# Vision tower kernel on eight cores: reciprocals of attention in a bank of their own, spread by GpSimd, and the order table of attention rewritten

## The chip, the cores and the metric

The kernel runs on all 8 cores of one Trainium2 chip, each core with 4 of the 32 images. TensorE (PE in the profile) multiplies, VectorE (DVE), ScalarE (ACT) and GpSimd (POOL) do elementwise work, SyncE (SP) issues most DMAs. The metric is the device time of the slowest core in microseconds (us). Times of a profiled execution are counted from the start of that core's span.

## The reference

For each image, a sum of exponentials gives 128 tokens of width 1024, to which a class token is added in front. Then one transformer block:

```python
h = L0_tok_ref(log_dt, Lambda, x, 1024)                       # (32, 128, 1024)
h = concatenate([cls_tok, h], axis=1)                         # 129 tokens
h = h + attn(layernorm(h), wq, wk, wv, wo)
h = h + ffn(layernorm(h), bases, alphas)

# attn: 32 heads of 32, 8 key/value heads, rotary positions, causal softmax
scores = einsum('bhqd,bhkd->bhqk', q, k) / sqrt(32)
attn = softmax(where(allowed, scores, NEG), axis=-1)
out = einsum('bhqk,bhkd->bhqd', attn, v) @ wo.T
# ffn: one product with W_q = sum_k alphas_k * bases_k, where bases are -1 or 1
```

With 129 tokens the chunk selection of the reference allows all that the causal mask allows.

## The kernel before, in words

`prelude` computes the tokens and the quantized weights. `transformer` does the rest, and it is what the change touches. Its work is a list of steps that `schedule` (L729) returns; each engine walks the whole list, in its own function, and issues for each step the instructions that are its part. So the list alone sets the order on every engine, and nothing is reordered at run time. Semaphores between the engines do the waiting.

Products are done in three passes, with each operand split into a high part that TensorE takes at its faster rate (`wh`, `th`) and the rest (`wl`, `tl`). Weights come in 14 panels of 256 columns: panel 0 values, 1 keys, 2 to 5 queries, 6 to 9 output projection, 10 to 13 the last product. `split n` is ScalarE's copy of panel n into its high part (L1041), `low n` the subtraction that gives the low part, on VectorE for panels up to 8 (L1162), on GpSimd from 9 (L996). SyncE loads panel n when panel n - 2 is done with its buffer: when `low` of it has run, and for output panels also `sums` of it, three GpSimd additions over the heads of a group for the class token (L1011). `oc p` is the class token's output product for panel p (L1308).

Query block i (`q i`, i = 0 to 7) is a product of 24 matmuls (L1241), VectorE's two instructions (L1140, L1141) and GpSimd's rope, two instructions that end in `QT` (L1021, L1024).

Attention runs in 8 units. A unit (b, kb) is image b and half kb of the heads, 16 heads of 128 queries by 128 keys, in four quarters j of 4 heads. `UNIT` lists them. In the double loop at the end of `schedule`, the outer index u is called a unit step here, the inner j its slot. Unit u goes through:

- `sc u j`: TensorE's scores into bank `pS` (L1335, blocks 4 kb to 4 kb + 3 of `QT` must be roped), VectorE's mask addition into `pr` (L1183) and reduction to `top` (L1187).
- `ex u j`: ScalarE's exponentials with their sums (L1078), and with j = 3 the class token's (`ecls`, L1084).
- `t u j`: TensorE turns the quarter into bank `pT` (L1346), ScalarE copies it to `pt` (L1090).
- `pv u`: TensorE's product with the values into a bank `pO`, two of them in turn (L1355).
- `on u`: VectorE adds the class token's share to the sums (`ecls`, L1193) and takes the reciprocal (`rec`, L1195).
- `rb u`: ScalarE spreads the 16 reciprocals of a row over 512 columns (`recb`, written as `last_tokens`, L1061).
- `a u`: TensorE turns the spread reciprocals (L1278) into an item bank; ScalarE copies `pO` to `ob` (L1051); VectorE multiplies the bank with `ob` (L1199).
- `al u`: ScalarE writes the high part of the attended values (L1067), VectorE the low part `tl` (L1171).

`o p b half` adds panel p's part of the output projection of image b, from the heads of one half: 12 matmuls (L1241) and VectorE's addition to `x` (L1226). It waits for `al` of that unit. `ms b` and `m b` are the statistics of the second normalization (L1113 to L1118, and `rstd` on GpSimd, L988) and the normalized rows (L1130). `y b half` turns them (L1272), ScalarE and VectorE write high and low part (L1045, L1174). `f p b` is the last product, 24 matmuls, followed by its store. Tile 4 is the class token (CLS).

Steps whose name is in `ITEMS` are items: each takes the next bank in turn (`banks_of`, L779). Within attention there are only two item banks, `pI0` and `pI1`, outside it four. TensorE may write an item only when VectorE has taken the item that had the bank before.

The fill table in `schedule` puts items and other steps at (u, j) beside the unit's own steps. The lines that set the place of `a`, `al`, `on` and `rb` before:

```python
            if u >= 2 and j < 2:
                s += [("a", u - 2) if j == 0 else ("al", u - 2)]
            s += fill.get((u, j), [])
            if u >= 1 and j == 2:
                s += [("on", u - 1)]
            if u >= 1 and j == 3:
                s += [("rb", u - 1)]
```

## Time and profile before

| What | Value |
|---|---|
| Runs before | 361.49 us median of 3 (361.44 to 371.28) |
| Profiled execution, its own time | 361.1 us |
| Its span, slowest core (core 7) | 359.3 us |
| Spans of the other cores | 353.1 to 358.3 us |
| TensorE busy | 282.3 us, 79% |
| VectorE busy | 217.3 us, 60% |
| ScalarE busy | 169.3 us, 47% |
| GpSimd busy | 151.1 us, 42% |
| Mean granted TensorE clock, core 7 | 0.900 |

The span is the time from the first to the last instruction of a core. Busy is the time in which an engine runs an instruction; matmul ends are modelled. The granted clock is a share of full speed, 1.00 is 2.4 GHz and 0.50 is 1.2 GHz. In a row of the timeline the bracket at the end is how long the engine was idle before the row and which engine's instruction ended the wait.

### The profile page before, as it was taken

What the parts mean: (1) busy time and instruction counts of PE and PEld (TensorE: products, weight loads), DVE (VectorE), ACT (ScalarE), POOL (GpSimd) and SP (SyncE); (2) the same over time, 40 slices, a digit from 0 to 9 for tenths busy, and PEclk for the clock granted to TensorE, in tenths of its full rate; (3) what the DMA queues carried; (4) which work ended last, traced back from release to release, by engine and by line L of the source; (5) the groups of instructions that cost most, each with busy time, mean ns of one, the idle gap of its engine ahead of it and who ended that gap; (6) DMA issues with size and microseconds to landing.
All of it is one profiled execution on the core that took longest, in us unless ns stands there. A gap on an engine that the chain in (4) does not pass through costs nothing.

```text
span 359.3 us, 7644 instructions; the slowest of 8 cores (353.1 to 359.3 us)
## 1 busy us (share of the span) xinstructions
PE 282.3 (79%) x3084; PEld 251.5 (70%) x3084; DVE 217.3 (60%) x365; ACT 169.3 (47%) x454; POOL 151.1 (42%) x104
## 2 busy tenths in 40 slices
PE   0444419666399999979997489879788899799996
...
GB/s 208 338 120 169 368 258 46 256 240 133 144 244 0 192 280 229 5 117 33 87 2 117 51 67 1 3 0 2 2 2 2 0 42 77 148 19 58 47 44 46
DMA packets 17203, 37.66 MB, mean 105 GB/s; under 512 B 9840, under 2 KB 12432, under 8 KB 13840
## 3 DMA queue, kind: packets, MB, share of 16 engines
...
q14 instruction: 10, 0.08, 0.1%
...
## 4 chain that ended last, share of the span: by engine, by line
PE 51%; DVE 10%; issue 5%; POOL 3%; ACT 2%; DVEq 0%; ACTq 0%
PE pI L1241 25%; PE pT L1241 13%; PE pS L1335 4%; DVE pr L1183 3%; PE pS L1241 3%; PE pT L1346 2%; PE pO L1355 1%; DVE xn L1130 1%; ACT pr L1078 1%; POOL rs L1021 1%; DVE ob L1199 1%; PE pI L1308 1%; POOL wsum L1011 1%; PE pI L1272 1%; DVE ecls L1193 1%
## 5 line engine op out<-in xcount | busy, mean ns | idle before, releaser
L1078 ACT ACTIVATE pr<-pr,top 128x128 f32<-128x128 f32 x128 | 49.5, 392 | 11.3 <-DVE top L1187 11.3
L669 PE MATMUL pW<-pick,base 128*128 128x32 bf16 x768 | 21.5, 185 | 25.9 <-POOL pick L361 13.8
L1021 POOL TENSOR_TENSOR rs<-rs,rope 128x512 f32<-128x512 f32 x10 | 22.7, 2275 | 40.7 <-DVE KT L1145 27.0
L669 PEld LDWEIGHTS pW<-pick,base 128*128 128x128 bf16 x768 | 20.8, 102 | 26.5 <-POOL pick L361 13.8
L690 PE MATMUL pW<-work 128*64 128x64 f32 x512 | 21.9, 253 | 20.0 <-DVE work L649 10.2
L1241 PE MATMUL pI<-w,th 128*128 128x256 f32 x176 | 33.6, 290 | 3.7 <-DVE ob L1199 3.7
L1241 PE MATMUL pI<-wh,th 128*128 128x256 f32 x100 | 30.2, 302 | 6.8 <-DVE tl L1171 4.0
L690 PEld LDWEIGHTS pW<-work 128*64 128x64 f32 x512 | 20.3, 166 | 21.4 <-issue 14.9
L988 POOL TENSOR_TENSOR rstd<-mv,minus_half 128x1 f32<-128x1 f32 (+1 forms) x7 | 3.9, 552 | 66.6 <-DVE mv L1118 66.6
L1241 PEld LDWEIGHTS pI<-w,th 128*128 128x128 f32 x176 | 27.2, 191 | 4.7 <-DVE ob L1199 4.3
L1226 DVE TENSOR_TENSOR x<-pI,x 128x256 f32<-128x256 f32 x37 | 15.4, 416 | 24.1 <-PE pI L1241 23.9
L1090 ACT ACTIVATE pt<-pT 128x512 f32<-128x512 f32 x32 | 18.9, 591 | 22.8 <-PE pT L1346 22.8
L1241 PE MATMUL pI<-wl,th 128*128 128x256 f32 x100 | 28.8, 288 | 0.0
L1241 PE MATMUL pI<-wh,tl 128*128 128x256 f32 x100 | 28.8, 288 | 0.0
L1241 PEld LDWEIGHTS pI<-wh,th 128*128 128x128 f32 x100 | 19.5, 195 | 9.0 <-issue 5.4
L1241 PE MATMUL pI<-w,tl 128*128 128x256 f32 x88 | 24.9, 282 | 0.0
L1183 DVE TENSOR_TENSOR pr<-pS,mask 128x512 f32<-128x512 f32 x32 | 21.9, 683 | 4.9 <-PE pS L1335 4.8
L1078 ACT ACTIVATION_READ_ACCUMULATOR pr<-pr,top 128x1 f32 x128 | 24.3, 190 | 0.0
L1187 DVE TENSOR_REDUCE top<-pr 128x4 f32<-128x516 f32 x32 | 22.1, 691 | 1.1
L1335 PE MATMUL pS<-KT,QT 32*128 32x128 f32 x256 | 19.5, 292 | 3.1 <-POOL QT L1024 3.1
L1041 ACT ACTIVATE w<-stage 128x2048 fp32r<-128x2048 f32 x5 | 9.6, 1915 | 26.2 <-PE pI L1241 17.8
L1241 PE MATMUL pI<-th,w 128*128 128x512 f32 x64 | 21.9, 414 | 0.0
...
## 6 DMA issues: line engine op xcount, KB each, us to landing
stage<-in_panels SPq DMA_DIRECT2D x10, 1024.0 KB, 5.7
base<-in_bases POOLq DMA_DIRECT2D x8, 1024.0 KB, 9.4
wf<-wfs SPq DMA_DIRECT2D x4, 1024.0 KB, 9.2
stage<-wf SPq DMA_DIRECT2D x4, 1024.0 KB, 6.1
...
```

Of the source, the lines that this page charges most:

```text
L669: last = nc.tensor.matmul(pW[n % 2 if n < LATE else 1][:, i, OB * b:OB * (b + 1)], base[n % NBASE][:, b, P * i:P * (i + 1)], pick[:, NPART ...
L690: last = nc.tensor.matmul(pK[i % 2][64 * r:64 * r + NB * NA, q * NBT:(q + 1) * NBT], G[u][:, h * NB * NA:(h + 1) * NB * NA], b[u][:, h * N ...
L1021: nc.gpsimd.tensor_tensor(both(rs[r % 2][:]), both(rs[r % 2][:]), sin, ALU.mult).then_inc(sin_done, 1)
L1041: nc.scalar.activation(wh[place_of(n)].rearrange("p i n -> p (i n)"), stage[n % 2][:], ACT.Copy).then_inc(split_high, 1)
L1078: last = nc.scalar.activation(v, v, ACT.Exp, scale=-1.0, bias=top[par][:, 4 * j + m:4 * j + m + 1], accum_out=sums[par][:, 4 * j + m:4 * j ...
L1090: nc.scalar.activation(pt[j][:], pT[j % 2][:], ACT.Copy).then_inc(pt_copied, 1)
L1183: V_.tensor_tensor(v, four(pS[j % 2]), mask[:].unsqueeze(1).broadcast_to([P, 4, T]), ALU.add).then_inc(masked, 1)
L1187: V_.tensor_reduce(tops(top[par], j), with_zero(pr[par], j), AX.X, ALU.min).then_inc(top_ready, 1)
L1226: V_.tensor_tensor(res, bank[:, 0:PW], res, ALU.add).then_inc(item_taken, 1)
L1241: last = nc.tensor.matmul(out, lhs(a, i), rhs(b, i), start=(i == blocks.start and k == 0), stop=(i == blocks.stop - 1 and k == 2))
L1335: last = nc.tensor.matmul(pS[r][:, m * T:(m + 1) * T], QT[rows, 4 * kb + m, tile_cols(b)], KT[rows, kb, tile_cols(b)], start=True, stop=True)
L1346: last = nc.tensor.transpose(pT[j % 2][:, m * T:(m + 1) * T], pr[u % 2][:, c:c + T], ident[:])
```

## The change

The turned reciprocals get a bank of their own, `pR`; the second `pO` goes, and `a` is no item any more. `rb` becomes a copy on GpSimd. Of the division, ScalarE now copies `pR` to `ob` (in step `a`), and a new step `am` on VectorE multiplies `ob` with `pO`. `al` is now ScalarE's high part alone, and VectorE's low part is a step of its own, `tl`, one slot later, behind the slot's scores. `on` and `rb` move from slots 2 and 3 to slot 1, `a` from slot 0 of the step after next to slot 3 of the next step. The units run in another order, (2, 0) ahead of (0, 1). In the fill table `sums 6` and `sums 7` come later, `oc`, `q`, `o` and `y` steps lie in other slots, `split 10` and `low 10` move from (8, 1) to (8, 0). Behind attention `f 0 0` moves ahead of `o 0 3 1`, and `f 1 0` ahead of `y 3 1`.

```diff
-UNIT = [(0, 0), (1, 0), (0, 1), (1, 1)] + [(b, kb) for b in range(2, NB) for kb in range(2)]
+UNIT = [(0, 0), (1, 0), (2, 0), (0, 1), (1, 1), (2, 1), (3, 0), (3, 1)]
-ITEMS = ("x", "cv", "cvt", "ck", "ckt", "v", "k", "q", "a", "o", "oc", "y", "f", "fc")
+ITEMS = ("x", "cv", "cvt", "ck", "ckt", "v", "k", "q", "o", "oc", "y", "f", "fc")
...
-    s += [("q", 0), ("low", 5), ("q", 1), ("split", 6), ("q", 2), ("sums", 6), ("low", 6), ("q", 3)]
-    s += [("split", 7), ("q", 4), ("sums", 7), ("low", 7)]
+    s += [("q", 0), ("low", 5), ("q", 1), ("split", 6), ("q", 2), ("low", 6), ("q", 3)]
+    s += [("split", 7), ("q", 4), ("sums", 6), ("low", 7)]
...
-        (8, 0): [("o", 1, 2, 1)], (8, 1): [("o", 2, 2, 1), ("split", 10), ("low", 10)],
+        (8, 0): o(2, 1, 1) + [("split", 10), ("low", 10)] + y(1)[:1], (8, 1): o(2, 1, 2) + y(1)[1:], (8, 2): o(2, 1, 3) + [("ms", 2)],
...
-            if u >= 2 and j < 2:
-                s += [("a", u - 2) if j == 0 else ("al", u - 2)]
+            if u >= 2 and j in (1, 2):
+                s += [("am", u - 2), ("al", u - 2)] if j == 1 else [("tl", u - 2)]
+            if u >= 1 and j == 1:
+                s += [("on", u - 1), ("rb", u - 1)]
+            if u >= 1 and j == 3:
+                s += [("a", u - 1)]
             s += fill.get((u, j), [])
-            if u >= 1 and j == 2:
-                s += [("on", u - 1)]
-            if u >= 1 and j == 3:
-                s += [("rb", u - 1)]
...
-        pO = [ctx.enter_context(nc.psum_tensor(f"pO{k}", [P, 4 * T], F32)) for k in range(2)]
+        pO = ctx.enter_context(nc.psum_tensor("pO", [P, 4 * T], F32))
+        pR = ctx.enter_context(nc.psum_tensor("pR", [P, 4 * T], F32))
...
+                elif kind == "rb":
+                    u = step[1]
+                    pool.wait_ge(on_done, u + 1)
+
+                    if u >= 1:
+                        pool.wait_ge(spread_turned, u)
...
+                    nc.gpsimd.tensor_copy(recb.rearrange("p (m j d) -> p m j d", m=4, j=4),
+                                          rec[u % 2][:].rearrange("p (j m) -> p m j", m=4).unsqueeze(3)
+                                          .broadcast_to([P, 4, 4, HD])).then_inc(spread, 1)
...
                 elif kind == "a":
                     u = step[1]
-                    act.wait_ge(pv_done, u + 1)
+                    act.wait_ge(spread_turned, u + 1)
 
                     need(act, attended, u)
-                    nc.scalar.activation(ob[:], pO[u % 2][:], ACT.Copy).then_inc(o_copied, 1)
...
+                    nc.scalar.activation(ob[:], pR[:], ACT.Copy).then_inc(spread_copied, 1)
                 elif kind == "al":
                     kb = UNIT[step[1]][1]
-                    act.wait_ge(item_taken, ITEM["a", step[1]] + 1)
+                    act.wait_ge(divided, step[1] + 1)
...
-                elif kind == "a":
-                    dve.wait_ge(item_ready, number + 1)
-                    dve.wait_ge(o_copied, step[1] + 1)
-                    V_.tensor_tensor(ob[:], bank[:], ob[:], ALU.mult).then_inc(item_taken, 1)
+                elif kind == "am":
+                    dve.wait_ge(spread_copied, step[1] + 1)
+                    dve.wait_ge(pv_done, step[1] + 1)
+                    V_.tensor_tensor(ob[:], pO[:], ob[:], ALU.mult).then_inc(divided, 1)
...
+                elif kind == "a":
+                    u = step[1]
+                    pe.wait_ge(spread, u + 1)
+
+                    need(pe, spread_copied, u)
+                    for m in range(4):
+                        last = nc.tensor.transpose(pR[:, m * T:(m + 1) * T], recb[:, m * T:(m + 1) * T], ident[:])
+                    last.then_inc(spread_turned, 1)
```

GpSimd's queue between query block 2 and query block 5, before (`rs` and `QT` are the rope of a block, `wsum` the sums of a panel):

```order
L1024 TENSOR_TENSOR QT<-QT,rs0 128x512
L1011 TENSOR_TENSOR wsum0<-stage0 128x512
L1011 TENSOR_TENSOR wsum0<-wsum0,stage0 128x512 x2
L1021 TENSOR_TENSOR rs1<-rs1,rope 128x512
L1024 TENSOR_TENSOR QT<-QT,rs1 128x512
L1021 TENSOR_TENSOR rs0<-rs0,rope 128x512
L1024 TENSOR_TENSOR QT<-QT,rs0 128x512
L1011 TENSOR_TENSOR wsum1<-stage1 128x512
```

The same queue of GpSimd after the change, from the end of query block 2's rope:

```order
L1041 TENSOR_TENSOR QT<-QT,rs0 128x512
L1038 TENSOR_TENSOR rs1<-rs1,rope 128x512
L1041 TENSOR_TENSOR QT<-QT,rs1 128x512
L1038 TENSOR_TENSOR rs0<-rs0,rope 128x512
L1041 TENSOR_TENSOR QT<-QT,rs0 128x512
L1016 TENSOR_TENSOR wsum0<-stage0 128x512
L1016 TENSOR_TENSOR wsum0<-wsum0,stage0 128x512 x2
```

The sums of panel 6 now stand behind the ropes of blocks 3 and 4.

VectorE's order in a plain unit step (step 4), before (`ob` is the division, `tl` the low part, `x` an addition of `o`, `ecls` and `rec` are `on`):

```order
L1187 TENSOR_REDUCE top<-pr 128x4
L1199 TENSOR_TENSOR ob<-pI,ob 128x512
L1226 TENSOR_TENSOR x<-pI,x 128x256
L1171 SCALAR_TENSOR_TENSOR tl<-ob,vcol,th 128x4x128
L1226 TENSOR_TENSOR x<-pI,x 128x256
L1183 TENSOR_TENSOR pr<-pS,mask 128x4x128
L1187 TENSOR_REDUCE top<-pr 128x4
L1183 TENSOR_TENSOR pr<-pS,mask 128x4x128
L1187 TENSOR_REDUCE top<-pr 128x4
L1226 TENSOR_TENSOR x<-pI,x 128x256
```

VectorE's order in the same unit step after the change:

```order
L1236 TENSOR_TENSOR x<-pI,x 128x256
L1209 TENSOR_TENSOR ob<-pO,ob 128x512
L1203 TENSOR_TENSOR ecls<-sums,ecls 128x16
L1205 RECIPROCAL rec<-ecls 128x16
L1236 TENSOR_TENSOR x<-pI,x 128x256
L1193 TENSOR_TENSOR pr<-pS,mask 128x4x128
L1197 TENSOR_REDUCE top<-pr 128x4
L1193 TENSOR_TENSOR pr<-pS,mask 128x4x128
L1197 TENSOR_REDUCE top<-pr 128x4
L1181 SCALAR_TENSOR_TENSOR tl<-ob,vcol,th 128x4x128
L1236 TENSOR_TENSOR x<-pI,x 128x256
```

`ecls` and `rec` now stand ahead of the second pair of scores, and `tl` behind it.

GpSimd's queue around panel 10, before (`after_queries` is `low 10`, `wl` is `low 11`, `rstd` belongs to `ms`):

```order
L988 TENSOR_TENSOR rstd<-mv,minus_half 128x1 x2
L996 TENSOR_TENSOR after_queries<-stage,after_queries 128x2048
L988 TENSOR_TENSOR rstd<-mv,minus_half 128x1
L996 TENSOR_TENSOR wl<-stage,wh 128x2048
L988 TENSOR_TENSOR rstd<-mv,minus_half 128x1
```

GpSimd's queue there after the change (the copies into `last_tokens` are `rb 5`, `rb 6` and `rb 7`):

```order
L1027 COPY last_tokens<-rec 128x512 x2
L993 TENSOR_TENSOR rstd<-mv,minus_half 128x1
L1027 COPY last_tokens<-rec 128x512
L993 TENSOR_TENSOR rstd<-mv,minus_half 128x1
L1001 TENSOR_TENSOR after_queries<-stage,after_queries 128x2048
L1027 COPY last_tokens<-rec 128x512
L993 TENSOR_TENSOR rstd<-mv,minus_half 128x1
L1001 TENSOR_TENSOR wl<-stage,wh 128x2048
```

`rb 7` stands directly behind `low 10`.

## Rows read from the trace of the kernel before

**Rows 1.** Busy time by stretch: start:end, length, five engines, PEclk, DMA share, GB/s.

```profile
157.93:170.69 12.76, 10.93 (x45) 7.75 (x44) 6.79 (x9) 3.19 (x16) 10.06 (x7) 0.73 0.35 106
178.34:209.77 31.43, 24.05 (x167) 17.74 (x165) 22.17 (x34) 20.97 (x79) 19.17 (x11) 0.84 0.19 67
209.77:281.40 71.63, 62.33 (x561) 52.20 (x561) 50.90 (x100) 53.50 (x206) 1.65 (x3) 1.00 0.01 2
281.40:297.40 16.00, 14.44 (x121) 13.05 (x118) 8.71 (x17) 8.66 (x19) 5.10 (x2) 1.00 0.13 49
```

**Rows 2.** Timeline of TensorE's scores, core 7, then core 6, then core 5.

```profile
159.76 1.93 PE L1335 MATMUL pS<-KT,QT 32*128 32x128 f32 x16 [1.83 <-POOL QT L1024]
160.74 1.16 PE L1335 MATMUL pS<-KT,QT 32*128 32x128 f32 x16 [1.82 <-POOL QT L1024]
170.09 1.16 PE L1335 MATMUL pS<-KT,QT 32*128 32x128 f32 x16
156.95 1.16 PE L1335 MATMUL pS<-KT,QT 32*128 32x128 f32 x16 [1.83 <-POOL QT L1024]
164.69 1.16 PE L1335 MATMUL pS<-KT,QT 32*128 32x128 f32 x16
```

**Rows 3.** Timeline of GpSimd, 147 to 204 us: start, length, line, operation.

```profile
153.09 1.30 POOL L1011 TENSOR_TENSOR wsum<-stage 128x512 f32<-128x512 f32 x1
154.47 2.65 POOL L1011 TENSOR_TENSOR wsum<-wsum,stage 128x512 f32<-128x512 f32 x2
...
158.44 1.27 POOL L1024 TENSOR_TENSOR QT<-QT,rs 128x512 f32<-128x512 f32 x1
159.67 3.32 POOL L1021 TENSOR_TENSOR rs<-rs,rope 128x512 f32<-128x512 f32 x1
```

**Rows 4.** Busy time of 160 to 167 us, columns as in rows 1.

```profile
160.00:167.00 7.00, 7.00 (x29) 4.75 (x28) 4.75 (x6) 3.19 (x16) 6.78 (x4) 0.51 0.19 80
```

**Rows 5.** Timeline of all engines, 176 to 226 us, at the first output product.

```profile
198.81 4.51 POOL L996 TENSOR_TENSOR w<-stage,w 128x2048 fp32r<-128x2048 f32 x1 [2.77 <-ACT w L1041]
...
201.40 2.47 DVE L1171 SCALAR_TENSOR_TENSOR tl<-ob,vcol,th 128x512 fp32r<-128x512 f32 x1 [3.67 <-ACT th L1067]
...
204.01 0.55 PE L1241 MATMUL pI<-wh,th 128*128 128x256 f32 x1 [4.03 <-DVE tl L1171]
```

**Rows 6.** Chain that ended last, 209 to 225 us, unit step 3.

```profile
210.91 0.68 DVE pr L1183
...
213.54 0.69 DVE ob L1199
...
214.28 1.70 PE pI L1241 x12
...
217.94 1.63 PE pI L1241 x12
219.57 0.44 PE pT L1346 x4
...
224.54 0.68 DVE pr L1183
```

**Rows 7.** Timeline of all engines, 278 to 328 us, unit step 8.

```profile
285.64 0.50 PE L1241 MATMUL pI<-w,th 128*128 128x256 f32 x2 [1.29 <-DVE ob L1199]
...
286.38 0.75 DVE L1171 SCALAR_TENSOR_TENSOR tl<-ob,vcol,th 128x512 fp32r<-128x512 f32 x1 [0.46 <-ACT th L1067]
...
288.23 4.59 POOL L996 TENSOR_TENSOR after_queries<-stage,after_queries 128x2048 fp32r<-128x2048 f32 x1 [21.64 <-ACT after_queries L1041]
...
289.70 1.29 DVE L1113 BATCH_NORM_STATS2 stats<-x 128x6 f32<-128x512 f32 x2
...
291.34 1.51 DVE L1193 TENSOR_TENSOR ecls<-sums,ecls 128x16 f32<-128x16 f32 x1
```

**Rows 8.** A group of the page, a DMA issue of it, and core 6's span.

```profile
L988 POOL TENSOR_TENSOR rstd<-mv,minus_half 128x1 f32<-128x1 f32 (+1 forms) x7 | 3.9, 552 | 66.6 <-DVE mv L1118 66.6
...
stage<-in_panels SPq DMA_DIRECT2D x10, 1024.0 KB, 5.7
...
core 6: 358.3 us, clock 0.900
```

More of the change, by code:

```diff
@@ L744, in schedule @@
     s += [("low", 4), ("split", 5)]
-    s += [("q", 0), ("low", 5), ("q", 1), ("split", 6), ("q", 2), ("sums", 6), ("low", 6), ("q", 3)]
-    s += [("split", 7), ("q", 4), ("sums", 7), ("low", 7)]
+    s += [("q", 0), ("low", 5), ("q", 1), ("split", 6), ("q", 2), ("low", 6), ("q", 3)]
+    s += [("split", 7), ("q", 4), ("sums", 6), ("low", 7)]
+    o = lambda b, half, *panels: [("o", p, b, half) for p in panels]
     fill = {
-        (0, 0): [("oc", 0)], (0, 1): [("q", 5)], (0, 2): [("split", 8), ("oc", 1)], (0, 3): [("q", 6), ("sums", 8)],
-        (1, 1): [("q", 7), ("low", 8)], (1, 3): [("oc", 2)], (2, 0): [("sums", 9), ("split", 9)], (2, 2): [("low", 9)],
-        (2, 3): [("o", 0, 0, 0), ("oc", 3), ("ms", CLS)],
-        (3, 0): [("o", 1, 0, 0), ("o", 2, 0, 0), ("m", CLS)], (3, 2): [("o", 3, 0, 0)], (3, 3): [("o", 0, 1, 0)],
-        (4, 0): [("o", 1, 1, 0)], (4, 1): [("o", 2, 1, 0)], (4, 2): [("o", 3, 1, 0)] + y(CLS)[:1], (4, 3): [("o", 0, 0, 1)],
-        (5, 0): [("o", 1, 0, 1)] + y(CLS)[1:], (5, 1): [("o", 2, 0, 1)], (5, 2): [("o", 3, 0, 1), ("ms", 0)],
-        (5, 3): [("m", 0), ("o", 0, 1, 1)], (6, 0): [("o", 1, 1, 1)], (6, 1): y(0)[:1] + [("o", 2, 1, 1)],
-        (6, 2): y(0)[1:] + [("o", 3, 1, 1), ("ms", 1)], (6, 3): [("m", 1), ("o", 0, 2, 0)], (7, 0): [("o", 1, 2, 0)],
-        (7, 1): y(1)[:1] + [("o", 2, 2, 0)], (7, 2): y(1)[1:] + [("o", 3, 2, 0)], (7, 3): [("o", 0, 2, 1)],
-        (8, 0): [("o", 1, 2, 1)], (8, 1): [("o", 2, 2, 1), ("split", 10), ("low", 10)],
-        (8, 2): [("o", 3, 2, 1), ("ms", 2)], (8, 3): [("o", 0, 3, 0)],
@@ new lines, in schedule @@
+        (0, 0): [("q", 5)], (0, 2): [("q", 6), ("sums", 7)], (0, 3): [("split", 8)], (1, 0): [("low", 8)],
+        (1, 1): [("q", 7)], (1, 3): [("oc", 0), ("sums", 8)], (2, 0): [("split", 9), ("oc", 1)], (2, 1): [("low", 9)],
+        (2, 3): o(0, 0, 0) + [("oc", 2), ("sums", 9)],
+        (3, 0): o(0, 0, 1), (3, 1): o(0, 0, 2), (3, 2): o(0, 0, 3), (3, 3): o(1, 0, 0),
+        (4, 0): o(1, 0, 1), (4, 1): o(1, 0, 2), (4, 2): o(1, 0, 3), (4, 3): [("oc", 3)] + o(2, 0, 0),
+        (5, 0): o(2, 0, 1) + [("ms", CLS)], (5, 1): o(2, 0, 2) + [("m", CLS)], (5, 2): o(2, 0, 3), (5, 3): y(CLS) + o(0, 1, 0),
@@ L1164, in _ @@
                                      ALU.subtract).then_inc(split_low, 1)
-                elif kind in ("x", "y", "al"):
+                elif kind in ("x", "y", "tl"):
+                    if kind == "tl":
+                        step = ("al", step[1])
                     dve.wait_ge(high_ready, HIGHS[step] + 1)
@@ L1273, in item @@
                                                    xn[NORMS[norm] % 2][0:rows, c:c + P], ident[0:rows, 0:rows])
-                elif kind == "a":
-                    u = step[1]
-                    pe.wait_ge(spread, u + 1)
-                    for m in range(4):
-                        last = nc.tensor.transpose(bank[:, m * T:(m + 1) * T], recb[:, m * T:(m + 1) * T], ident[:])
                 elif kind in ("cv", "ck"):
```

37 lines of the change are left out of this document (19 added, 18 removed).

## The prediction

> **What bounds the kernel now.** I read the table of busy time first, then the busy time by stretches, then the timeline at each place where TensorE stands still, and the chain of waits for one unit step. TensorE leads the table of busy time and is the bound nearly everywhere; what an order can give back is its idle time, and the time at its lower clock that follows some of it. Four stretches matter [rows 1]. From 157.93 to 170.69 us (first scores and query block 5) TensorE is idle 1.8 us and its granted clock is 0.73 on average. From 178.34 to 209.77 it is idle 7.4 us at 0.84. From 209.77 to 281.40 (unit steps 3 to 7 of the table in `schedule`) it is idle 9.3 us at the full clock. From 281.40 to 297.40 (step 8 to the last product of tile 3's first half) it is idle 1.6 us. What follows keeps its order apart from one product, `f 0 0`, that moves ahead of `o 0 3 1`; the table has as many products ahead of `y 3 0` as before, and I cost it at nothing.
>
> In a plain step the chain is: scores done at 210.91, two mask additions and two reductions on VectorE, then the division `ob`, and only then the next product, since the turned reciprocals stand in the item bank that it wants [rows 6]. TensorE waits about 1.3 us there, once a step (1.29 in step 8 [rows 7]). The profiled execution took 361.1 us (span 359.3 and 1.8 around it), and the median of the three runs is 361.49, so 0.4 is added at the end.
>
> **The start of attention.** `sums 6`, three GpSimd additions, moves behind query block 4. In the trace they run from 153.09 to 157.12, and the rope of block 3 ends at 159.71; the first scores wait 1.83 us for it [rows 2, 3]. Four microseconds earlier it is ready at 155.7, before TensorE wants it at 157.93. So the wait goes, and what is late next is TensorE itself. After the wait the granted clock was 0.51 for 7.0 us on core 7, the level of 1.2 GHz [rows 4]; core 5 had its scores in 1.16 instead of 1.93 after an equal wait [rows 2]. The half clock costs 7.0 x 0.49 = 3.4. Together 5.2 us on core 7. The price of the half clock is not the same on all cores: from the first scores to the second pair core 7 needed 10.93 us (159.76 to 170.69), core 6 9.35, core 5 7.74 [rows 2]. So the same wait was followed by a loss of 3.2, 1.6 or nothing, and for a half clock that this trace doesn't show I take the middle, 1.6, with 0 and 3.3 as its ends.
>
> It isn't kept whole. The panel 8 load waits for `sums 6`, which now ends near 168.1: block 4's rope starts at 159.4 beside VectorE's `low 7` and takes 3.3, as in the trace, its second half 1.3, the sums 4.0 [rows 3]. With 5.7 us for the load [rows 8], ScalarE's `split 8` (1.9) ends near 175.7 instead of being ready early, and behind it in ScalarE's order stand the copy of `t 0 0` and the last exponentials of unit 0. TensorE has block 7 (5.5 us) to cover that. Then `on 0` is ready near 180.5, held a little by `sums 7`; its spread is behind `sums 7` on GpSimd and ends near 182.9, 2.1 us after TensorE wants to turn it. `a 0`, `oc 0`, `pv 0`, `t 1 0` and the scores of unit 2 follow, `on 1` near 191 to 193, `rb 1` 1.3 more, and then, behind it on GpSimd, `low 9`. In the trace `low 9` took 4.51, and VectorE's `tl` of unit 0, issued at 201.40, lasted 2.47 instead of the 0.75 of a later one [rows 7]: it ended 0.5 after `low 9` did. The first output product began at 204.01 [rows 5]. After the change `tl 0` is again inside `low 9`, which ends near 196.5 to 199. The product begins at 197.2 if TensorE stays at the full clock, at 199.6 if it doesn't. The gone wait for query block 7 (unit 2 is now (2, 0)) is in this. So at step 3 core 7 is 4.4 to 6.8 us ahead, 5.6 in the middle. Core 6, 1.0 us shorter [rows 8], lost 1.6 less to the half clock and gains that much less, so it is then 0.6 behind core 7, and the slowest core gains 5.0: **-5.0**.
>
> **Steps 3 to 7.** The reciprocals now have a bank of their own and are turned a step earlier, so the wait for `ob` is gone: -1.3 a step. What is late next is `tl`, moved behind the second pair of scores: VectorE needs 2.63 us for the two additions and reductions, 0.75 for `tl`, 0.1 of latency, 3.5 in all; TensorE has one product (1.63), four turnings (0.44) and `a` (0.5, an estimate from the four turnings) to put beside it, 2.6 [rows 6, 7]. The wait is 0.9. A plain step took 13.63 (210.91 to 224.54, where the next scores are done); less the 1.3 of the wait and 0.3 of what restarting cost (1.70 for a product after a wait, and a gap of 0.1) 12.0 are left, and 12.0 + 0.9 = 12.9. Step 4 has `oc 3` ahead of the product, wait 0.4. Step 5 is worse. VectorE carries the class token's statistics (the same three instructions took from 289.70 to 291.34 for a tile [rows 7], and with what lies between them I take 1.8) and `xn` (0.8) ahead of the second scores. Counted from the end of the first scores, VectorE's order is: scores to 2.7, an addition 3.15, statistics 4.95, `am` 5.65, `on` 6.2, an addition 6.6, `xn` 7.4, scores 10.2, `tl` 10.95, the addition of `o 3 2 0` 11.4. TensorE's is: product 1.5, turnings 1.9, product 3.4, turnings 3.8, scores 4.9, product 6.5, turnings 7.0, `a` (its spread ready at 7.5) 8.1, `y 4 0` 8.5. `y 4 1` takes the bank of `o 3 2 0`: a wait of 3.0. In step 7 `m 0` and `y 0 0` delay VectorE alike; `o 0 2 1` waits 1.65. Waits: 0.9 + 0.4 + 3.0 + 0.9 + 1.65 = 6.85. Work: 62.33 (busy before) - 0.9 (two turnings of tile 1 go to step 8) + 0.5 (`oc 3` comes) = 61.9. Sum 68.8 against 71.63: **-2.8**. The copy `rb` leaves ScalarE, which was busy 53.50 of these 71.63 us [rows 1], so that is worth nothing. The 3.0 us wait in step 5 is longer than the 1.83 that was followed by a half clock: **+1.6**, its ends 0 and 3.3.
>
> The spread on GpSimd has no row. From below, a GpSimd instruction on one column takes 0.55 [rows 8]; from above, one of 512 columns with two inputs takes 1.3 alone and 3.3 beside VectorE [rows 3, 5]. I take 1.3, the nearest row alone; `on` ends 5.3 to 6.2 after the scores and `a` is wanted at 7.7, so up to 1.4 costs nothing. The Trainium skill (GPSIMD Engine Reference, Key points) says elementwise work is about twice as fast on VectorE. The trace agrees (1.3 against VectorE's 0.69 [rows 6]), and by that rule the spread is an estimated 1.4, which leaves the sum alone.
>
> **Step 8.** `split 10` and `low 10` move from slot 1 to slot 0, ahead of `am 6`, `on 7` and `rb 7`. Before, `low 10` ran from 6.8 to 11.4 us into the step; `ecls` of `on 7`, 16 columns, came late in it, took 1.51 and ended with it [rows 7]. Now `split 10` runs from 3.0 to 4.9 (behind the copy of `t 7 0` and the exponentials) and `low 10` from 4.95 to 9.55. `y 1 0`'s high part follows `split 10`, so VectorE's low part ends at 6.2; TensorE (turnings 0.6, product 2.1, `y 1 0` 2.5, turnings 3.0, product 4.5) wants that bank for `y 1 1` and waits 1.7. `am 6` ends at 6.9, and `ecls` is then held to the end of `low 10`. Behind it stands the addition of `o 2 2 1`, 10.4, whose bank `o 3 2 1` wants at 7.1: a wait of 3.35. `rb 7` is behind `low 10` too, ready by 11.3, before it is wanted. Then the rest in order, each as long as in the chain: five products, the turnings of `t 7 3` and `a 7`, and `pv 7`, 9.4 together. The last ends at 19.9 against 16.0: **+3.9**. The half clock after 5 us idle out of 10: **+1.6**, its ends as above. Not at all held: +0.9. The Trainium skill (GPSIMD Engine Reference, Specifications) says that GpSimd shares its SBUF interfaces with VectorE and contends with VectorE instructions that have two SBUF inputs. The trace agrees for `ecls` and `tl`; the statistics beside `low 10`, with one input, took their 1.29 unheld [rows 7].
>
> Sum: -5.0 - 2.8 + 1.6 + 3.9 + 1.6 = -0.7. 361.1 - 0.7 + 0.4 = 360.8.
>
> **The rivals.** (1) *The holds and the lower clock don't come*, the clean gain of the separate bank: -6.8 - 2.8 + 0.9 = -8.7, 352.8. For it: core 5 kept its clock after 1.8 us [rows 2]. Against it: `ecls` and `tl` each ended with or just behind GpSimd's instruction. (2) *The spread becomes the bound*, the slower side: if it takes 3.3, as a rope beside VectorE, `rb` ends at 9.5 in a step, `a` at 10.1, and each of five steps is 1.7 longer; -0.7 + 8.5 = +7.8, 369.3. It decides from a spread of about 1.4 to 2.4 us. Against it: at that moment VectorE works from PSUM. (3) *The start gives 1.8 only* (the late panel 8 eats the rest) and both half clocks come whole: -1.8 - 2.8 + 3.3 + 3.9 + 3.3 = +5.9, 367.4.
>
> **How the numbers follow.** Forecast (own range 356.5 to 365.5) 0.60; rival 1 0.21; rival 2 0.10; rival 3 0.09. A measurement of this kernel tells 2% from no change, 354.3 to 368.7 here. Faster: nearly all of rival 1, 0.20; slower: most of rival 2, 0.08; same: the rest, 0.72. The range of eight in ten takes most of rival 1 and of rival 3: 353 to 367.
>
> **What would show it.** Right: the first scores follow query block 4 with no wait; the first output product begins 4 to 7 us earlier; in plain steps TensorE waits about 0.9 us for `tl` and never for `ob`; a wait of some 3 us before `y 4 1`; an `ecls` of about 2.7 us in step 8 with `o 3 2 1` waiting behind it. Wrong: copies on GpSimd longer than 1.4 us, `a` waiting for the spread in steps 3 to 7, a step of 12.5 us or less, or step 8 no longer than before.

## The result, and the profile after

| | Before | After |
|---|---|---|
| Median | 361.47 us of 4 runs | 357.05 us of 4 runs (356.02 to 357.62) |
| Profiled execution | 361.1 us | 357.62 us |
| Its span, slowest core | 359.3 us (core 7) | 355.8 us (core 4) |
| Other cores | 353.1 to 358.3 us | 350.5 to 354.5 us |

The ratio is 0.989, with a 95% interval of 0.986 to 0.991: 1.1% faster, and a difference that lies within the 2%. The forecast was 360.8 with a range of 353 to 367. Here and below, ratios leave out executions in which one half of the chip ran slower at a lower clock, while medians are over all executions.

The cores begin attention at different times (query block 4 ended between 153.9 and 158.7 us on the eight cores after, between 154.4 and 158.9 before), so I compare stretches that are counted from the end of query block 4, each a mean over the eight cores of the profiled execution. "Start" goes to the first scores of unit step 3, "steps 3 to 7" to the start of `pv 6`, and the rest to the last matmul. The first scores of steps 4 to 7 divide the middle.

| us | Start | Steps 3 to 7 | `pv 6` to the end | Sum |
|---|---|---|---|---|
| Before | 50.5 (48.4 to 51.8) | 70.7 | 75.6 (74.7 to 76.2) | 196.8 |
| After | 44.7 (44.4 to 45.0) | 69.3 | 80.0 (79.9 to 80.2) | 193.9 |
| Difference | -5.8 | -1.4 | +4.4 | -2.9 |

The busy time by stretches of the changed kernel, core 4, columns as in [rows 1]:

```profile
158.66:171.00 12.34, 12.34 (x76) 10.10 (x77) 9.99 (x15) 4.85 (x24) 10.57 (x7) 1.00 0.10 25
203.68:274.00 70.32, 63.23 (x557) 52.50 (x558) 49.96 (x100) 49.70 (x199) 4.71 (x8) 0.98 0.02 8
274.00:295.30 21.30, 16.79 (x122) 15.38 (x123) 12.26 (x20) 8.61 (x19) 5.67 (x3) 0.84 0.16 50
183.00:203.68 20.68, 15.23 (x102) 9.29 (x100) 12.64 (x19) 13.43 (x49) 15.34 (x10) 0.83 0.38 132
240.00:250.00 10.00, 8.08 (x59) 5.63 (x60) 4.14 (x9) 4.29 (x19) 0.00 (x0) 0.83 0.00 0
```

Behind query block 4 TensorE is now busy without a break at the full clock, where before it was idle 1.8 of 12.76 us and had 0.73 [rows 1]. Steps 3 to 7 take 70.3 instead of 71.6 us. Step 8, counted as in [rows 1], takes 21.3 instead of 16.0 us: 4.5 idle and a clock of 0.84.

The timeline of TensorE, core 4, only rows with a bracket (idle before, and what ended it), from the end of unit 0's scores to the end of step 8, and then the wait for `xn 3`; two shorter waits at 190.57 and 191.75 (0.35 and 0.55) are left out:

```profile
182.79 0.66 PE L1359 MATMUL pR<-ident,last_tokens 128*128 128x128 f32 x4 [0.93 <-POOL last_tokens L1027]
...
196.86 0.55 PE L1251 MATMUL pI<-wh,th 128*128 128x256 f32 x1 [4.46 <-DVE tl L1181]
...
213.37 0.36 PE L1251 MATMUL pI<-wh,th 128*128 128x256 f32 x1 [1.07 <-DVE tl L1181]
...
226.53 0.39 PE L1251 MATMUL pI<-wh,th 128*128 128x256 f32 x1 [0.33 <-DVE x L1236]
...
241.50 0.43 PE L1282 MATMUL pI<-ident,xn 32*128 32x32 f32 x4 [2.71 <-DVE x L1236]
242.35 0.39 PE L1251 MATMUL pI<-wh,th 128*128 128x256 f32 x1 [0.42 <-DVE cl L1184]
...
256.83 0.36 PE L1251 MATMUL pI<-wh,th 128*128 128x256 f32 x1 [1.07 <-DVE tl L1181]
...
265.14 0.63 PE L1282 MATMUL pI<-ident,xn 128*128 128x128 f32 x4 [0.48 <-DVE xn L1138]
...
271.25 0.39 PE L1251 MATMUL pI<-wh,th 128*128 128x256 f32 x1 [1.03 <-DVE x L1236]
...
279.87 0.66 PE L1282 MATMUL pI<-ident,xn 128*128 128x128 f32 x4 [1.61 <-DVE tl L1184]
...
283.86 0.80 PE L1251 MATMUL pI<-w,th 128*128 128x256 f32 x2 [2.90 <-DVE x L1236]
...
312.86 0.63 PE L1282 MATMUL pT<-ident,xn 128*128 128x128 f32 x4 [2.33 <-DVE xn L1138]
```

No row names `ob` any more, and in steps 3 to 7 none names the spread (`last_tokens`). The first output product, at 204.01 on core 7 before [rows 5], begins at 196.86 on core 4 and at 196.15 on core 7. The plain steps 3 and 6 wait 1.07 for `tl`, and the wait ahead of `y 4 1` in step 5 is 2.71.

The timeline of VectorE, then of GpSimd, in step 8 of the same core; [rows 7] has the stretch before:

```profile
279.12 0.69 DVE L1184 TENSOR_TENSOR tl<-pI,th 128x512 fp32r<-128x512 f32 x1 [2.70 <-ACT th L1062]
279.73 0.68 DVE L1209 TENSOR_TENSOR ob<-pO,ob 128x512 f32<-128x512 f32 x1
280.33 2.91 DVE L1203 TENSOR_TENSOR ecls<-sums,ecls 128x16 f32<-128x16 f32 x1
283.28 0.25 DVE L1205 RECIPROCAL rec<-ecls 128x16 f32<-128x16 f32 x1
283.45 0.36 DVE L1236 TENSOR_TENSOR x<-pI,x 128x256 f32<-128x256 f32 x1
```

```profile
278.69 4.51 POOL L1001 TENSOR_TENSOR after_queries<-stage,after_queries 128x2048 fp32r<-128x2048 f32 x1 [5.11 <-ACT after_queries L1058]
283.59 0.61 POOL L1027 COPY last_tokens<-rec 128x512 f32<-128x512 f32 x1 [0.39 <-DVE rec L1205]
```

`ecls` has 16 columns. It began inside `low 10`, took 2.91 us and ended with it; the addition that frees the bank of the next product stood behind it, and TensorE waited 2.90 us, until 283.86. The wait of 1.61 ahead of `y 1 1` has another source: VectorE's low part of `y 1 0` waited 2.70 us for ScalarE's high part, which stands behind `split 10`.

### The profile page after: what moved, and what is told of

It reads as the page before. It is cut to its first block, busy times and chain, and to the rows that moved or that the text cites. A ratio compares the mean times of both kernels' runs of the same rounds, so it can differ in the third digit from the quotient of the medians.

```text
span 355.8 us, 7645 instructions; the slowest of 8 cores (350.5 to 355.8 us)
## 1 busy us (share of the span) xinstructions
PE 281.1 (79%) x3084; PEld 250.5 (70%) x3084; DVE 219.3 (62%) x365; ACT 165.0 (46%) x446; POOL 156.2 (44%) x112
## 4 chain that ended last, share of the span: by engine, by line
PE 53%; DVE 10%; issue 4%; POOL 3%; ACT 2%; DVEq 0%; POOLq 0%; ACTq 0%
PE pI L1251 26%; PE pT L1251 12%; PE pS L1340 3%; DVE pr L1193 3%; PE pS L1251 3%; PE pO L1368 3%; PE pT L1351 2%; DVE tl L1181 2%; DVE xn L1138 2%; POOL wsum L1016 2%; DVE ecls L1203 1%; PE pT L1282 1%; PE pI L1313 1%; DVE x L1236 1%; DVE ob L1209 1%
## 5 line engine op out<-in xcount | busy, mean ns | idle before, releaser
L1251 PE MATMUL pI<-w,th 128*128 128x256 f32 x176 | 34.8, 297 | 2.9 <-DVE x L1236 2.9
L1038 POOL TENSOR_TENSOR rs<-rs,rope 128x512 f32<-128x512 f32 x10 | 20.7, 2074 | 36.7 <-DVE KT L1153 27.1
L690 PEld LDWEIGHTS pW<-work 128*64 128x64 f32 x512 | 19.3, 157 | 19.8 <-issue 14.7
L1251 PE MATMUL pI<-wh,th 128*128 128x256 f32 x84 | 25.5, 304 | 8.4 <-DVE tl L1181 6.6
L1027 POOL COPY last_tokens<-rec 128x512 f32<-128x512 f32 x8 | 4.9, 612 | 45.0 <-DVE rec L1205 45.0
L1251 PE MATMUL pI<-wh,tl 128*128 128x256 f32 x84 | 24.4, 290 | 0.0
L1251 PE MATMUL pI<-wl,th 128*128 128x256 f32 x84 | 24.4, 290 | 0.0
L1251 PEld LDWEIGHTS pI<-wh,th 128*128 128x128 f32 x84 | 16.5, 197 | 10.4 <-issue 7.2
L1058 ACT ACTIVATE wh<-stage 128x2048 fp32r<-128x2048 f32 x6 | 11.4, 1918 | 21.2 <-PE pT L1251 12.2
L1351 PEld LDWEIGHTS pT<-ident,pr 128*128 128x128 f32 x128 | 15.0, 146 | 8.7 <-issue 8.2
```

Source lines behind the costliest of these rows:

```text
L690: last = nc.tensor.matmul(pK[i % 2][64 * r:64 * r + NB * NA, q * NBT:(q + 1) * NBT], G[u][:, h * NB * NA:(h + 1) * NB * NA], b[u][:, h * N ...
L1038: nc.gpsimd.tensor_tensor(both(rs[r % 2][:]), both(rs[r % 2][:]), sin, ALU.mult).then_inc(sin_done, 1)
L1058: nc.scalar.activation(wh[place_of(n)].rearrange("p i n -> p (i n)"), stage[n % 2][:], ACT.Copy).then_inc(split_high, 1)
L1251: last = nc.tensor.matmul(out, lhs(a, i), rhs(b, i), start=(i == blocks.start and k == 0), stop=(i == blocks.stop - 1 and k == 2))
L1351: last = nc.tensor.transpose(pT[j % 2][:, m * T:(m + 1) * T], pr[u % 2][:, c:c + T], ident[:])
```

## The experiments

Twelve kernels, measured in three groups; each group has its own runs of the kernel before, and the ratios are to these. The slowest core is mostly one that begins attention late, and query block 4 ends up to 8 us apart on the cores of one execution. In the profiles of `e3`, `e4`, `e7`, `b1`, `b2`, `e8` and the two best kernels some cores also had a granted clock of 0.81 for 4 to 23 us. But for two cores of `best_b` that was before block 4 ended, where the stretches don't see it. So a ratio can show 1 or 2 us less or more than the stretches do, and both are given. "Sum" is the sum of the table above, from the end of block 4 (193.9 for the changed kernel).

| Run | Median us | Ratio to before, 95% interval | Start | Steps 3 to 7 | Rest | Sum |
|---|---|---|---|---|---|---|
| Changed kernel | 357.05 | 0.989, 0.986 to 0.991 | 44.7 | 69.3 | 80.0 | 193.9 |
| `e1_low10_late` | 352.10 | 0.973, 0.970 to 0.976 | 44.6 | 69.3 | 74.4 | 188.3 |
| `e2_sums6_back` | 362.34 | 1.001, 0.999 to 1.003 | 47.8 | 69.3 | 79.9 | 197.0 |
| `e3_tl_slot1` | 357.12 | 0.988, 0.983 to 0.992 | 42.3 | 68.7 | 80.7 | 191.7 |
| `e4_spread_act` | 363.57 | 1.005, 1.001 to 1.008 | 47.0 | 70.0 | 81.4 | 198.4 |
| `e5_low9_late` | 357.98 | 0.989, 0.986 to 0.992 | 44.8 | 69.3 | 80.1 | 194.2 |
| `e6_class_spread` | 355.07 | 0.982, 0.980 to 0.984 | 44.5 | 66.6 | 80.1 | 191.2 |
| `e7_low12_late` | 356.40 | 0.985, 0.981 to 0.989 | 44.4 | 69.3 | 77.4 | 191.1 |
| `b1_bank_only` | 359.56 | 0.996, 0.993 to 0.998 | 49.4 | 68.1 | 76.4 | 193.9 |
| `b2_start_only` | 360.06 | 0.99, no interval | 45.0 | 73.6 | 74.7 | 193.3 |
| `e8_low9_behind_tl` | 357.56 | 0.985, 0.979 to 0.992 | 41.6 | 69.3 | 79.9 | 190.8 |
| `best_a` | 346.31 | 0.952, 0.945 to 0.959 | 41.5 | 66.6 | 71.3 | 179.4 |
| `best_b` | 344.81 | 0.951, 0.946 to 0.956 | 42.2 | 63.3 | 72.9 | 178.4 |

**`low 10` later (`e1_low10_late`).** The changed kernel with panel 10's split in slot 2 of step 8.

```diff
-        (8, 0): o(2, 1, 1) + [("split", 10), ("low", 10)] + y(1)[:1], ...
+        (8, 0): o(2, 1, 1) + y(1)[:1], ...
-        (8, 2): o(2, 1, 3) + [("ms", 2)],
+        (8, 2): o(2, 1, 3) + [("ms", 2), ("split", 10), ("low", 10)],
```

> The changed kernel with split 10 and low 10 moved from slot 0 to slot 2 of unit step 8. Theory (ecls is held by GpSimd's low 10): ecls of on 7 takes 0.2 us instead of 2.9, TensorE no longer waits ahead of o 3 2 1 nor for y 1 1, and the stretch from t 7 0 to the last product of tile 3's first half shrinks from 21.3 us by 3.5 to 5.5; time 352 to 354. Rival (VectorE has simply too much to do in step 8, statistics and normalized rows of tile 1 among it): the wait ahead of o 3 2 1 stays, less than 1 us is gained.

Measured 352.1. VectorE in its step 8, core 4:

```profile
273.71 0.68 DVE L1209 TENSOR_TENSOR ob<-pO,ob 128x512 f32<-128x512 f32 x1
274.31 0.17 DVE L1203 TENSOR_TENSOR ecls<-sums,ecls 128x16 f32<-128x16 f32 x1
274.51 0.25 DVE L1205 RECIPROCAL rec<-ecls 128x16 f32<-128x16 f32 x1
```

The same `ecls`, now with nothing on GpSimd beside it, takes 0.17 instead of 2.91, both waits of step 8 are gone, the clock is 1.00, and `pv 6` to `pv 7` takes 10.4 instead of 16.6 us. One place in the table costs 5.6 us in the stretches and 4.9 in the medians; how it divides between `low 10` beside `ecls` and `split 10` ahead of `y 1 0` this run doesn't say, since both moved. `low 10` now stands beside VectorE's `tl 7`, which takes 2.76 instead of 0.74 us, and TensorE doesn't wait for it: the hold is still there and costs nothing in its new place.

**`sums 6` back (`e2_sums6_back`).** The changed kernel with `sums 6` at its old place, ahead of `low 6`.

```diff
-    s += [..., ("q", 2), ("low", 6), ("q", 3)]
-    s += [("split", 7), ("q", 4), ("sums", 6), ("low", 7)]
+    s += [..., ("q", 2), ("sums", 6), ("low", 6), ("q", 3)]
+    s += [("split", 7), ("q", 4), ("low", 7)]
```

> The changed kernel with sums 6 back behind query block 2. Theory (the sums delayed the rope of block 3): the first scores wait 1.8 us again, followed on most cores by a half clock, so 1.8 to 5 us are lost ahead of the second pair of scores; but split 8 is early again and the turning of unit 0's reciprocals waits less, so 1 to 2 come back by unit step 3: 357.5 to 360.5. Rival (the order of the units or the removed wait for query block 7 gave the start's gain): no change, 357.

Measured 362.34, above what the theory gave. The wait of 1.82 us is back on all cores and the start takes 47.8 instead of 44.7: 1.8 of wait and 1.3 behind it (the clock between 150 and 170 us was 0.91 on six of the cores, and 1.00 on all cores of the changed kernel). What the theory expected back didn't come: the turning of unit 0's reciprocals still waits 0.92 for the spread. The 3.1 compare with 5.3 in the medians and 4.5 by the ratios; where the rest lies I can't show from one profile each.

**The start alone (`b2_start_only`).** The kernel before, with the sums and the class token's products moved back and nothing else.

```diff
-    s += [..., ("q", 2), ("sums", 6), ("low", 6), ("q", 3)]
-    s += [("split", 7), ("q", 4), ("sums", 7), ("low", 7)]
+    s += [..., ("q", 2), ("low", 6), ("q", 3)]
+    s += [("split", 7), ("q", 4), ("sums", 6), ("low", 7)]
...
-        (0, 0): [("oc", 0)], (0, 1): [("q", 5)], (0, 2): [("split", 8), ("oc", 1)], (0, 3): [("q", 6), ("sums", 8)],
+        (0, 1): [("q", 5)], (0, 2): [("split", 8), ("sums", 7)], (0, 3): [("q", 6)],
...
-        (2, 3): [("o", 0, 0, 0), ("oc", 3), ("ms", CLS)],
-        (3, 0): [("o", 1, 0, 0), ("o", 2, 0, 0), ("m", CLS)], (3, 2): [("o", 3, 0, 0)], (3, 3): [("o", 0, 1, 0)],
...
+        (2, 3): [("o", 0, 0, 0), ("oc", 2), ("sums", 9)],
+        (3, 0): [("o", 1, 0, 0), ("o", 2, 0, 0)], (3, 2): [("o", 3, 0, 0), ("oc", 3), ("ms", CLS)], (3, 3): [("m", CLS), ("o", 0, 1, 0)],
```

> The kernel before with only the start of the change: sums 6 behind query block 4, the others and the class token's products moved back after it; bank, spread, split 10 and low 10 as before. Theory (the start is worth 5 to 6 us by itself: the wait of 1.82 us before the first scores goes, and the low clock behind it): first scores without a wait, query block 4 to the first scores of step 3 in 44 to 47 us instead of 48.4 to 51.8; time 355 to 358. Rival (the start's gain needs the early turning of the bank of its own or the new order of the queries): no wait before the scores but the time is lost again before step 3; 359.5 to 362.

Measured 360.06 against 363.11 of its own runs of before: the time is the rival's. But the start went from 50.5 to 45.0, as the theory has it and all but 0.3 of what the whole change gives there: neither the bank nor the unit order is needed for it. The loss lies behind the start. I had moved `oc 3` and the class token's statistics from step 2 to slot 2 of step 3 with it, and that step took 16.5 instead of 13.6, with a new wait of 1.89 for an addition of VectorE's. Not all of the start's gain is due to `sums 6`: it was worth 3.1 in `e2`, and the rest comes with the other moves, `oc 3` among them (1.05 us of TensorE, which left the start), which no run takes apart.

**The bank alone (`b1_bank_only`).** The kernel before with the reciprocals in the bank `pR`, the division split into `a` and `am`, and all else at its old place (the spread on ScalarE, `al` as before).

```diff
-                s += [("a", u - 2) if j == 0 else ("al", u - 2)]
+                s += [("a", u - 2), ("am", u - 2)] if j == 0 else [("al", u - 2)]
...
-                    nc.scalar.activation(ob[:], pO[u % 2][:], ACT.Copy).then_inc(o_copied, 1)
+                    nc.scalar.activation(ob[:], pR[:], ACT.Copy).then_inc(spread_copied, 1)
```

> The kernel before with nothing changed but the bank: reciprocals turned into pR, one pO, division from pO, all steps where they were. Theory (the item bank's wait for the division cost 1.3 us a step): unit steps 3 to 7 lose 1.0 to 1.3 us each but give part of it back, since the division now also waits for ScalarE's copy of the turned reciprocals; 71.6 us fall to 66 to 69, time 356 to 359. Rival (the copy on ScalarE stands behind the exponentials and makes VectorE wait longer than the bank did): the five steps 71 us or more, 361 or more.

Measured 359.56, in the gap between theory and rival. Step 3 took 12.0 instead of 13.6, which is the 12.0 that the prediction had left once the wait for `ob` was gone; steps 3 to 7 are 2.6 us shorter in all (3.4 on the four cores whose clock stayed at 1.00 there, 1.9 on the four where it fell for 3.4 us), and with `tl` and the class token placed as in the change 1.2 of that is given back. The bank alone ends at the same sum as the whole change, 193.9, and the start alone at 193.3: most of what the two gain is lost again in step 8.

**`tl` early (`e3_tl_slot1`).**

```diff
-            if u >= 2 and j in (1, 2):
-                s += [("am", u - 2), ("al", u - 2)] if j == 1 else [("tl", u - 2)]
+            if u >= 2 and j == 1:
+                s += [("am", u - 2), ("al", u - 2), ("tl", u - 2)]
```

> The changed kernel with tl back in slot 1, directly behind al, ahead of the second pair of scores. Theory (a plain step's 0.9 us wait is the wait for tl behind the scores): TensorE's wait ahead of the first output product of a pair goes, but VectorE now stands idle for ScalarE's al and starts the second scores 0.7 to 1.5 us later, which TensorE's next products hide; plain steps 12.1 to 12.9 us, time 353 to 357. Rival (tl's new slot is what made the steps shorter, by letting VectorE go on): plain steps 13.3 us or more, time 359 to 361.

Measured 357.12, just above the theory's range. The plain steps 3 and 6 took 11.6 and 11.6 to 11.8 instead of 12.9 (12.1 or more expected), with no wait of 0.3 us or more, and `tl 0` ran before `low 9` and took 0.75. The loss is elsewhere: step 5 took 18.2 to 19.4 instead of 17.3 (it has a new wait of 0.88 for the spread, since `on` now stands behind `tl`, and a clock of 0.82 to 0.84 on five cores, where it was 0.90 on all cores after the change), step 4 took 0.5 more, and `pv 6` to the end 0.7 more. The stretches give 2.2 less, the medians nothing.

**The spread on ScalarE (`e4_spread_act`).** The same list, but `rb` is a ScalarE copy.

```diff
-                    nc.gpsimd.tensor_copy(recb.rearrange("p (m j d) -> p m j d", m=4, j=4),
-                                          rec[u % 2][:].rearrange("p (j m) -> p m j", m=4).unsqueeze(3)
-                                          .broadcast_to([P, 4, 4, HD])).then_inc(spread, 1)
+                    nc.scalar.activation(recb.rearrange("p (m j d) -> p m j d", m=4, j=4),
+                                         rec[u % 2][:].rearrange("p (j m) -> p m j", m=4).unsqueeze(3)
+                                         .broadcast_to([P, 4, 4, HD]), ACT.Copy).then_inc(spread, 1)
```

> The changed kernel with the spread of the reciprocals back on ScalarE, all else as it is. Theory (ScalarE has room, and the spread was off the path except behind sums 7 and low 10): unit steps 3 to 7 within 0.5 us, the first turning of reciprocals no longer waits 0.9 us behind sums 7; time 355.5 to 357.5. Rival (taking 0.6 us off ScalarE in each step shortened the steps): each of five steps 0.5 us or more longer, 359.5 or more.

Measured 363.57, which neither theory had. The copy itself costs the same: 621 ns on ScalarE, 612 on GpSimd. VectorE at unit 1's division, core 4 of that run:

```profile
190.89 0.67 DVE L1209 TENSOR_TENSOR ob<-pO,ob 128x512 f32<-128x512 f32 x1
191.49 4.16 DVE L1203 TENSOR_TENSOR ecls<-sums,ecls 128x16 f32<-128x16 f32 x1
```

In the changed kernel this `ecls` took 0.15, since `low 9` stands behind `rb 1` in GpSimd's queue and so can't begin before it. With `rb` off that queue `low 9` starts as soon as its panel is split, runs into `ecls`, and the turning of unit 1's reciprocals waits 4.37 instead of 0.55 us. Part of that comes back, since the first output product then waits 2.46 instead of 4.46; 2.3 of the 4.5 us in the stretches lie in the start, 0.7 more in steps 3 to 7 (the wait in step 7 is 1.53 instead of 1.03) and 1.4 behind, where five of the cores had the half clock for 6.8 us instead of 3.4 in step 8, and had it again after the wait for `xn 3`.

**`low 9` a slot later (`e5_low9_late`), then behind `tl 0` (`e8_low9_behind_tl`).**

```diff
-        ... (2, 0): [("split", 9), ("oc", 1)], (2, 1): [("low", 9)],
+        ... (2, 0): [("split", 9), ("oc", 1)], (2, 2): [("low", 9)],
```

> The changed kernel with low 9 moved from slot 1 to slot 2 of unit step 2, behind tl 0. Theory (tl 0 is held by low 9, 3.2 us instead of 0.75, and the first output product waits 4.5 us for it): tl 0 takes 0.75, the product begins about 2.4 us earlier and less time passes at the half clock; 353.5 to 355. Rival (ScalarE's high part of the attended values, which comes late behind split 9, is what the product waits for): the same wait with another releaser, 357.

Measured 357.98, outside the theory's range, and every stretch is as in the changed kernel to 0.1 us: `tl 0` still took 3.19. GpSimd, core 4 of that run:

```profile
187.99 0.61 POOL L1027 COPY last_tokens<-rec 128x512 f32<-128x512 f32 x1 [1.84 <-DVE rec L1205]
188.56 4.52 POOL L1001 TENSOR_TENSOR w<-stage,w 128x2048 fp32r<-128x2048 f32 x1
```

Nothing of GpSimd's stands between the two slots, so its own queue was not changed by the edit: the run says nothing about the hold. A wait does hold `low 9` back:

```diff
+                    if n == 9:
+                        pool.wait_ge(attended, 1)
```

> The changed kernel with one more wait on GpSimd: low 9 starts only when tl 0 has ended. Theory (tl 0 is held by low 9 beside it; it took 3.19 us against 0.75 for a later one, and the run with low 9 a slot later in the table did not move it in GpSimd's own order, where it still follows rb 1 directly): tl 0 takes 0.75, the first output product begins 2.4 us earlier after it, and if the shorter wait (2.0 instead of 4.5) is not followed by a low clock some 1.7 more; time 353 to 355. Rival (tl 0 is long for another reason, or the late low 9 and sums 9 take it back behind it): tl 0 still 3.2 or a new wait of 2 us or more, time 356 to 358.

VectorE, then TensorE, core 4 of that run:

```profile
189.58 0.74 DVE L1183 SCALAR_TENSOR_TENSOR tl<-ob,vcol,th 128x512 fp32r<-128x512 f32 x1
```

```profile
190.46 0.55 PE L1253 MATMUL pI<-wh,th 128*128 128x256 f32 x1 [1.91 <-DVE tl L1183]
```

`tl 0` takes 0.74 instead of 3.19, TensorE waits 1.91 instead of 4.46, and the start is 3.1 us shorter. The hold is shown. The time didn't follow: the median of 357.56 lies in the rival's range, though `tl 0` is short and no new wait came, and the ratio is 0.003 below that of the change with intervals that overlap. In this profile the slowest core ended block 4 at 161.2 us, 2.5 later than any core of the changed kernel's. That the gain counts is seen only in the sum of the kernel below that contains it.

**The class token spread out (`e6_class_spread`).**

```diff
-        ... (4, 3): [("oc", 3)] + o(2, 0, 0),
+        ... (4, 3): [("oc", 3)] + o(2, 0, 0) + [("ms", CLS)],
-        (5, 0): o(2, 0, 1) + [("ms", CLS)], (5, 1): o(2, 0, 2) + [("m", CLS)], (5, 2): o(2, 0, 3), (5, 3): y(CLS) + o(0, 1, 0),
+        (5, 0): o(2, 0, 1), (5, 1): o(2, 0, 2), (5, 2): o(2, 0, 3) + [("m", CLS)], (5, 3): o(0, 1, 0),
-        (6, 0): o(0, 1, 1), (6, 1): o(0, 1, 2), ...
+        (6, 0): y(CLS)[:1] + o(0, 1, 1), (6, 1): o(0, 1, 2) + y(CLS)[1:], ...
```

> The changed kernel with the class token's statistics a slot earlier, its normalized rows behind the second scores of step 5, and its two turnings in step 6. Theory (in step 5 y 4 1 waits 3 us for the bank of o 3 2 0, held up by VectorE's work for the class token): step 5 falls from 17.3 us to 13.5 or less with its half clock gone, step 6 grows by 0.5 to 1; 353.5 to 355. Rival (the work only moves and makes the same wait in step 6): 356 to 357.

Measured 355.07. Step 5 took 12.9 instead of 17.3 and step 6 14.7 instead of 12.9, with the clock at 1.00 in both: 2.7 less, against 2.5 from the ratios. The time is 0.1 above the theory's range.

**`low 12` behind `xn 3` (`e7_low12_late`).**

```diff
+                    if n == 12:
+                        pool.wait_ge(xn_ready, NORMS["m", 3] + 1)
```

> The changed kernel with GpSimd waiting for the normalized rows of tile 3 before low 12. Theory (the normalization of tile 3 is held 4.69 us instead of 0.8 by low 12, and the turning behind it waits): it takes 0.8 us, the wait of TensorE near 311 us goes, 2 to 2.5 us gained, 354.5 to 355.5. Rival (low 12 is then late for the products of panel 12): the wait comes back ahead of f 2 0, 356.5 to 358.

VectorE in the changed kernel, then in this run:

```profile
308.04 4.68 DVE L1138 TENSOR_SCALAR xn<-x,mv,rstd 128x1024 f32<-128x1024 f32 x1
```

```profile
307.97 0.80 DVE L1140 TENSOR_SCALAR xn<-x,mv,rstd 128x1024 f32<-128x1024 f32 x1
```

The wait of 2.33 is gone, and from `pv 6` to the end it is 2.6 us less. The ratio gives 0.004, 1.3 us, with intervals that overlap, and the time lies between theory and rival, so the gain is shown by the stretch alone. The hold was in the kernel before too, where the same `xn` took 4.68.

**All together.** `best_a` is the changed kernel with the edits of `e1`, `e6`, `e7` and `e8`; `best_b` adds that of `e3`.

> The changed kernel with four moves together: split 10 and low 10 in slot 2 of step 8, the class token's statistics and product a slot to a step later, low 12 on GpSimd behind xn 3, low 9 behind tl 0. Theory (the four are separate stretches and add up): -5.0, -2.5, -2.5 in the trace and -2.4; time 344 to 346. Rival (the low clock that goes in one stretch comes back in the next, or the moved low parts are late for their products): 347 to 351.

> The run above, and tl of each unit back in slot 1, ahead of on and of the second scores on VectorE. Theory (in the plain steps 3 and 6 the wait of 1.07 us for tl is the only one left; with tl early a step took 11.6 instead of 12.9, and what that cost in steps 5 and 8 was due to the class token and to low 10, which are out of the way here): 1 to 3 us less than the run above; 341 to 345. Rival (on and rb come later by tl's 0.75 and a waits for them in several steps): the same as the run above or up to 2 us more.

`best_a` took 346.31, just above the theory's range, at a ratio of 0.952. Behind block 4 it has 179.4 against 193.9: 14.5 less, and the four single runs gave 5.6 + 2.7 + 2.8 + 3.1 = 14.2. They add up, and the clock doesn't take them back: from `pv 6` on all cores took 71.3 us. `best_b` took 344.81, at 0.951. Its stretches are 1.0 shorter than those of `best_a`: 3.3 gained in steps 3 to 7, 0.7 lost at the start, where `on 1` now stands behind `tl 0` and its turning waits 3.26 us for the spread, and 1.6 in step 8, where TensorE waits 1.69 for an addition. The times alone don't tell the two apart. Both are faster than the kernel before by over 4%.

## Why the prediction was right or wrong

The sum was -0.7 and the stretches of the profiles show -2.9; the profiled executions differ by 3.5 and the medians by 4.4, and no trace says where the rest of that lies. The time lies in the range, and the sign and the places are right. Two steps missed, both in one direction: the term of the start was too small by 0.8, and what stands behind step 8, put at nothing, gave another 0.9.

*The start, -5.0.* The first scores follow query block 4 with no wait on any core, and the panel 8 work that comes late cost what was worked out: unit 0's spread was ready at 182.02 on core 7 (182.9 forecast). The copy took 0.61 instead of 1.3, `tl 0` was again inside `low 9`, and the first output product began at 196.15 on core 7 (197.2 to 199.6 forecast). The term is too small: -5.8 as a mean, and -7.1 on core 7 (-5.6 forecast). `oc 3`, 1.05 us of TensorE, left this stretch for step 4, and the forecast of the start doesn't name it. The product stood 1.0 us ahead of the early end of the forecast, and 0.7 of that is the shorter copy, behind which `low 9`, and with it `tl 0`, begins. The low clock that I had allowed for up to there came too late to matter: on core 7 it was 1.00 to 191 us and 0.50 from 192 to 201, and TensorE was idle anyway from 191.95 to 196.15. It began ahead of that wait on core 7 and inside it on core 4 (195.9), so this wait alone doesn't explain it. The start-only run shows 5.5 of it without the rest of the change.

*The hold of `tl 0`.* Right in mechanism, larger in size: 3.19 us against the 2.47 of before, since it began earlier inside `low 9`. It is what the start still left lying: 3.1 us.

*Steps 3 to 7, -2.8 and +1.6.* Together -1.2 forecast, -1.4 found, and the terms under it nearly so. A plain step was to take 12.9 and took 12.9, and the 12.0 under it was measured by the bank alone. The waits were 1.07, 0.33, 2.71 + 0.42, 1.07 and 0.48 + 1.03, together 7.1 (0.9, 0.4, 3.0, 0.9, 1.65 forecast, 6.85). Two prices were off without moving the sum much. The wait for `ob` wasn't 1.3 in each step before, but between 0.96 and 1.41, and the sum goes by busy time and not by it. `oc 3` takes 1.05 us of TensorE and not 0.5, and busy time was 63.2 with some 1.7 of it due to the half clock, 61.5 without (61.9 forecast). The low clock behind the wait in step 5 came on all eight cores: 0.83 over 10 us, 1.7 us, for which 1.6 was taken.

*Step 8, +3.9 and +1.6.* Waits of 1.61 and 2.90 (1.7 and 3.35 forecast), `ecls` at 2.91 (2.7), a clock of 0.84 over 21.3 us on cores 4 and 5 and of 0.92 on the other six, whose `pv 6` to `pv 7` is 0.3 shorter. On core 4 the step is 5.3 longer, against 5.5. With `split 10` and `low 10` moved, 5.6 came back. That the total fits is partly chance: the waits were 0.5 less than forecast, and the half clock there lasted 6.8 us on core 4, twice as long as on most cores.

*What stood in no term.* Before, five of the eight cores had a lower clock behind the wait of 2.33 for `xn 3` (0.90 between 305 and 322 us, some 1.5 us); after the change none had, though the wait is the same. I had costed everything behind step 8 at nothing, by the order of the products alone, and the low clock isn't in the order. That makes `pv 6` to the end +4.4 as a mean, not +5.5. (Ahead of `y 3 0` there are three `f` products now and not two; behind `o 3 3 1`, on which `xn 3` depends, there are two as before, and so the wait for it stayed 2.33.)

*The rivals.* The first (352.8) asked that the holds and the low clock don't come: they came. `e1_low10_late` measured 352.1, but that it meets this number is chance: it still has the hold of `tl 0` and the low clocks of the start and of step 5, and lacks only what step 8 had of both. The second fell with the copy's 0.61 us; no product or turning waited for the spread in steps 3 to 7. The third fell with the start.
